# Second layer of a graph kernel: VectorE's picks as a tensor-tensor compare with node numbers in PSUM, its weighted flags as scalar-tensor-tensor operations

**Profiler page.** How to read it: one execution, slowest core, us unless ns; L and a number is a source line. 1 busy time by engine, 2 the same in 40 slices (tenths; PEclk the granted TensorE clock), 3 DMA queues, 4 the chain that set the end, 5 groups by cost and what they waited for, 6 DMA issues and landing times. The chain is left out here.

```text
span 4114.9 us, 115055 instructions
## 1 busy us (share of the span) xinstructions
PE 3386.4 (82%) x24310; PEld 3078.9 (75%) x24311; DVE 3344.9 (81%) x11630; ACT 2818.9 (69%) x5830; POOL 3050.5 (74%) x3131
## 2 busy tenths in 40 slices
PE   6877777777777777778773999999999999999983
PEld 5766666666666666666663998998899899898882
DVE  5888877887787787878878888888888888888887
ACT  4655555555555555555554998999899899888872
POOL 6777777777777777777764777777777777777775
PEclk8999999999999999999995999999999999999995
DMA  7322222222222222222221222222222222222222
GB/s 159 67 60 60 60 60 60 60 59 59 59 60 60 60 59 60 59 60 59 60 62 47 61 59 57 59 59 60 59 59 60 57 60 60 59 60 59 59 55 56
DMA packets 224590, 253.42 MB, mean 62 GB/s; under 512 B 100945, under 2 KB 173650, under 8 KB 224258
## 3 DMA queue, kind: packets, MB, share of 16 engines
q0 software_dynamic: 99264, 211.16, 21.4%
q1 hardware_dynamic: 124994, 39.31, 4.1%
HBM read 238.61 MB, written 14.02 MB: 61 GB/s over the span
## 5 line engine op out<-in xcount | busy, mean ns | idle before, releaser
L539 POOL DMA_INDIRECT rows<-hi_rows,idx_g x1664 | 1585.2, 953 | 507.2 <-issue 490.8
L539 POOL DMA_INDIRECT rows<-x_rows,idx_g x1412 | 1381.5, 978 | 444.3 <-issue 414.5
L803 PE MATMUL psU<-x_parts,picks 128*128 128x256 f32 x9800 | 1257.0, 283 | 73.3 <-DVE picks L1442 58.6
L803 PEld LDWEIGHTS psU<-x_parts,picks 128*128 128x128 f32 x9800 | 1182.2, 189 | 77.9 <-issue 58.8
L951 ACT ACTIVATE picks<-picks,one_col 128x512 fp32r<-128x512 f32 x1200 | 773.8, 708 | 0.0
L657 PE MATMUL psU<-rows,ident 128*128 128x272 f32 x1664 | 493.7, 420 | 307.3 <-DMA rows<-hi_rows,idx_g 261.6
L1448 DVE TENSOR_SCALAR S<-psC,neg_local_g,weight_g 128x128 f32<-128x128 f32 x1680 | 677.0, 404 | 1.4 <-PE psP L784 0.9
L1469 DVE TENSOR_TENSOR hj<-hj,psP 128x129 f32 x1664 | 472.3, 284 | 247.7 <-PE psP L784 213.0
L784 PE MATMUL psP<-rows,S 128*128 x3328 | 567.9, 306 | 116.7 <-SPq L448 60.2
L710 PE MATMUL psP<-rows,S 128*128 128x136 f32 x3328 | 531.0, 297 | 136.6 <-DVE acc L1225 120.2
L784 PEld LDWEIGHTS psP<-rows,S 128*128 128x128 f32 x3328 | 471.2, 195 | 192.7 <-issue 164.2
(11 more groups left out here) (175 smaller groups left out, 3332.9 us busy)
## 6 DMA issues: line engine op xcount, KB each, us to landing
rows<-hi_rows,idx_g POOLq DMA_INDIRECT x1664
rows<-x_rows,idx_g POOLq DMA_INDIRECT x1412
starts<-starts_flat SPq DMA_DIRECT2D x832, 8.0 KB
starts<-starts_flat SPq DMA_DIRECT2D x832, 0.1 KB
ST<-edge_rows SPq DMA_DIRECT2D x50, 256.0 KB
through<-through_flat SPq DMA_DIRECT2D x208, 0.5 KB
hi_rows<-rows SPq DMA_DIRECT2D x12, 272.0 KB, 4.0
x_rows<-x_sb SPq DMA_DIRECT2D x7, 448.0 KB, 3.0
```

The source lines that it names most:

```text
L539: pool.indirect_dma_start(rows[:, slot(G) + k, 0:width], None, table, bass.IndirectOffsetOnAxis(ap=idx_g[:, slot(G) // K if rnd == 0 else ...
L803: mm = pe.matmul(U[:, e, :], picks[:, t % OHS, e * P:e * P + P], x1_parts_r[:, t, :, :].rearrange("p h c -> p (h c)"), start=(t == 0 and e ...
```

**Starting point.**

- median of 3 runs: 4120.07 us (4117.74 to 4120.76)
- profiled execution, its own time: 4116.66 us
- its span in the trace: 4114.9 us
- PE busy: 3386.4 us (82%)
- DVE busy: 3344.9 us (81%)
- ACT busy: 2818.9 us (69%)
- POOL busy: 3050.5 us (74%)

**Task.**

```python
def second_layer(features, edge_weights, src, tgt):
    msgs = features[src] * edge_weights[:, None]
    enhanced = segment_sum(msgs, tgt, n_nodes)
    counts = maximum(segment_sum(edge_weights, tgt, n_nodes), EPS)
    enhanced = enhanced / counts[:, None]
    mask = (counts > EPS)[:, None]
    return features * (1.0 - a * mask) + enhanced * (a * mask)

x = layernorm(x + first_layer(x, w1, w2, a, src, dst))
x = layernorm(x + second_layer(x, edge_weight, src, dst))
```

**Modification.** Three things change in VectorE's program. The picks were tensor-scalar operations (a tensor in SBUF, one scalar per partition from `node_id`); they become tensor-tensor operations whose second operand is one column of PSUM, repeated with stride zero. The node numbers are copied to PSUM once, ahead of the loop. The flags were tensor-scalar operations with two scalars per partition (compare, then multiply); they become scalar-tensor-tensor operations, with the weight as a stride-zero tensor from SBUF.

```diff
-                dve.tensor_scalar(picks[:, t % OHS, :], shared_id[buf % 2], node_id[:, t:t + 1], None, ALU.is_equal).then_inc(even_pick, 1)
+                dve.tensor_tensor(picks[:, t % OHS, :], shared_id[buf % 2], psC[:, P + t:P + t + 1].to_broadcast([P, B * P]), ALU.is_equal) \
+                    .then_inc(even_pick, 1)
...
-                op = dve.tensor_scalar(S[:, slot(G) + k, :], psC[:, 0:P], neg_local_g[:, parity(G), k:k + 1],
-                                       weight_g[:, parity(G), k:k + 1], ALU.is_equal, ALU.mult)
+                op = dve.scalar_tensor_tensor(out=S[:, slot(G) + k, :], in0=psC[:, 0:P], scalar=neg_local_g[:, parity(G), k:k + 1],
+                                              in1=weight_g[:, parity(G), k:k + 1].to_broadcast([P, P]), op0=ALU.is_equal, op1=ALU.mult)
...
             dve.tensor_copy(psC[:, 0:P], neg_iota[:, :]).then_inc(iota_ps, 1)
+            dve.tensor_copy(psC[:, P:P + NT], node_id[:, :]).then_inc(iota_ps, 1)
...
-            dve.wait_ge(iota_ps, 1)
+            dve.wait_ge(iota_ps, 2)
```

**Estimate beforehand.** The prediction took GpSimd's gathers in the second layer as the bound: shorter gathers save about 45 us, of which 34 are booked because of TensorE's own work, while VectorE's net 145 us fits. It gave 4086 us, range 4058 to 4130 us.

**Outcome.** The kernel now needs 1.2% less time.

The changed kernel took 4071.97 us (median of 4 runs, 4068.92 to 4073.97) against 4120.41 us for the kernel before beside it: a ratio of 0.9883, 95% interval 0.9869 to 0.9898. It is 48 us faster.

The account below looks back on a forecast made before the run.

Parts of the forecast that it names:

- GpSimd sets the pace: Second layer, 2300 to 4000 us: GpSimd's gathers, 1296.7 us busy and 403.8 us idle, fill the whole stretch.
- The tails of gathers and picks are waits for each other, and PSUM ends them: Second layer: reading one pick operand from PSUM ends the waiting; 1412 gathers lose 32 ns each, about 45 us.
- Each pick costs VectorE more: VectorE, second layer: 1250 picks go from 515 to 678 ns, about 204 us more work.
- The flags give some back: VectorE, second layer: 1680 flags go from 404 to 369 ns, giving 59 us back.
- VectorE still fits, with little room: Second layer: about 145 us net more VectorE work fits into 219.2 us of waiting by the additions to the sums.
- TensorE stops the stage from taking the whole gain: Second layer: TensorE, busy near nine tenths and more, can't be far behind; only 34 of 45 us are booked.
- the 219 us of waiting: VectorE, second layer: additions to the sums wait 219.2 us, mostly for TensorE, taken as room for added work.
- the 145 us of the forecast: VectorE's net added work: about 204 us more for picks, 59 us back from flags.
- The forecast's way to a slower kernel: Stride-zero flags cost 480 rather than 369 ns; VectorE's added 330 us makes it the bound, about 4170 us.

**Why the prediction was right, and where its sum was off.**

The main cause of the gain: GpSimd's gathers set the pace of the second layer, and VectorE's picks, which took all they read from SBUF, held up gathers that met them. With one operand in PSUM they no longer do. The 1412 gathers went from 1381.5 to 1332.9 us busy, 48.6 us less, and the kernel from 4120.41 to 4071.97 us, 48 us less. The forecast of 4086 us had this mechanism, but took off 11 us for TensorE that were not lost.

- **GpSimd sets the pace.** This held, though a full stretch alone does not show it: with the new picks and the old flags GpSimd filled the stretch from 2300 to 4000 us just as well, and VectorE set the pace. What shows it is that the last addition to the sums starts 10 us after the last gather, before and after the change. In four of the five kernels measured it does, and there the layer's time from first to last gather followed the gathers' busy time within 1.1 us, up to 132.4 us above the changed kernel's. One reading was too wide: TensorE is busy nine tenths and more in the second layer's loop, not in every slice of the page.
- **The tails of gathers and picks are waits for each other, and PSUM ends them.** This held, at 34 ns a gather (978 to 944) where 32 ns were forecast. In the kernel before, a gather that started under a pick was 103 ns above 944 ns on average, any other 7 ns. When the picks read the same stride-zero operand from SBUF instead of PSUM, with the same operation at nearly the same 681 ns, gathers rose to a mean of 1038 ns and the kernel to 4211.46 us, 2.0% slower than before. The Trainium skill, page "SBUF — State Buffer", section "SBUF: two separate sides", says that VectorE and GpSimd share one pair of SBUF ports as an exclusive lock, which a VectorE operation takes in a mode that uses both ports, or with two SBUF inputs against a GpSimd operation that reads SBUF, and that the other then blocks. The traces agree: a gather that began 0.03 us after a pick with both inputs in SBUF took 1.48 us, and none was longer than 975 ns once the picks read PSUM.
- **Each pick costs VectorE more.** This held: forecast 678 less 515 ns, measured 676 less 515, about 201 us for 1250 picks. The Trainium skill, page "VectorE: DVE Perf Modes", section "The perf-mode tier table", has 32-bit tensor-scalar operations from SBUF at twice the rate of tensor-tensor ones; the medians here, 478 against 676 ns, go the same way, by a factor of 1.4.
- **The flags give some back.** The mechanism was right and the size was off: 59 us were forecast, from 404 to 369 ns. The flag took 344 ns, so 1680 times 60 ns or 101 us came back. The instruction that the forecast took as its measure had the same form, but both its tensors came from SBUF with no stride of zero, and it multiplied and added; which of these makes the 25 ns was not isolated.
- **VectorE still fits, with little room.** This held: 1578 of 1700 us. How little is shown by the kernel with the new picks but the old flags of 405 ns. VectorE had 1630 us busy and the kernel took 4104.84 us, a ratio of 0.9938 instead of 0.9883: the gathers were just as short, but the last addition started 48 us after the last gather instead of 10 us. So the room is less than the 219 us of waiting that the forecast counted as room: the picks' 201 us alone were too much. The changed kernel added about 100 us net; whether the 145 us of the forecast would have fitted, no run shows, and so far the cheap flags were luck. The forecast's way to a slower kernel (a flag dear enough to make VectorE the bound) names a real limit; the flags' price kept the kernel on the right side of it.
- **TensorE stops the stage from taking the whole gain.** This step failed. Of the 45 us expected from the gathers 34 were booked, because TensorE was busy nine tenths of the time; all of the 48 us came. From 2300 to 3900 us TensorE was busy 1509.1 of 1600 us before the change, so 91 us were free, and the faster gathers asked for less than that: afterwards it did 1506 steps instead of 1467, 2.7% more, with 1531.6 us busy, 1.5% more, and 68 us stayed free. Why its busy time grew less than its steps was not isolated.

The change is worth more than its two halves taken alone. New flags alone made the kernel slower (4159.61 us, ratio 1.0077), since the gathers met the old picks more often and rose to 1007 ns in the stretch. New picks alone gave half of the gain. Together the picks free the gathers, and the flags give back half of the time on VectorE that the picks take.

**What to carry to other kernels.**

Where an engine that only issues work sets the pace, compare the median and the mean of its instructions; the tail's excess times the count is what it costs, and the timeline tells which instruction of another engine begins just before each long one. It can pay to make that other instruction slower, here by 40% in the median, if the engine that runs it has the time; look then for a cheaper form of its other work. Try halves of such a change together as well as alone: here less work on one engine alone brought more collisions.

**What the runs showed that was not expected.**

- Taking 60 ns off each flag, with nothing else changed, lengthened the kernel by 0.77%: VectorE waited 110 us more ahead of its additions from 2300 to 4000 us, and the gathers grew by 28 ns each in the stretch.
- A scalar-tensor-tensor operation with a stride-zero tensor as second operand (344 ns) is cheaper than the tensor-scalar operation with two scalars per partition that it replaces (404 ns), at 128 by 128 from PSUM.
- With both inputs in SBUF the picks were hardly held up themselves (longest 746 ns, median 681) while gathers were held for up to 0.6 us (longest 1551 ns); with the tensor-scalar picks both sides had a tail (picks to 710 ns at a median of 478).
